# A two-layer graph network on one core: 78 node tiles instead of 57 are visited beside the first layer, with 40 products in one visit instead of two visits of 20

## The chip, the cores and the metric

The kernel runs on one core of one Trainium2 chip. The metric is the device time of one execution in microseconds (us), lower is better. The engines are named as in the profile: PE (TensorE, matrix products; PEld are its weight loads), DVE (VectorE), ACT (ScalarE), POOL (GpSimd, which issues the indirect gathers) and SP (SyncE, which issues most of the other transfers).

## The reference

There are 12500 nodes with 64 features and 400000 edges, sorted by target node. Two layers follow each other, each with a residual:

```python
h = relu(layernorm(x))
msg = silu(layernorm(concat(h[src], edge_attr) @ W1 + b1) * g1 + be1)   # layer one
msg = silu(msg @ W2 + b2)
agg = segment_sum(msg, dst)
x = x + layernorm(silu(concat(agg, h) @ Wu + bu))
h = relu(layernorm(x))
agg = segment_sum(h[src], dst)                                          # layer two
x = x + relu((h + agg) @ M1 + c1) @ M2 + c2
```

## The kernel before

**Layer one** goes over 391 blocks of 1024 edges. For a block, POOL gathers eight times 128 rows of the source nodes (line 747), PE multiplies the edge features (line 760), DVE adds both into `z` (line 1411), and a pipeline over later steps normalises, turns, multiplies and adds up per target node. Step j of an engine works on block j in one stage and on earlier blocks in the later ones; PE adds up block j - 14 (line 792) at the step that computes the edge products of block j + 1. Four blocks make a round: ACT squares a whole round at once (line 1321) and then issues the load of the source indices for the round after the next, which POOL needs before it can gather. A gather of block n waits for `z` of block n - 4, whose buffer it fills again.

**Layer two as products.** The sum over the neighbours is a product of a 12500 x 12500 count matrix with the node rows. While layer one runs, the kernel also builds that matrix: two units a step, by products of one-hot rows (PE line 1208, DVE lines 1480 and 1482, ACT copies lines 1333 and 1335), and SP stores them (lines 1145 and 1147) to two tables in device memory. For each of the 98 tiles of 128 target nodes, `etab` holds the counts for the first 40 of 100 source groups (2 halves of 640 KB) and `ltab` those for the other 60 (1920 KB). A tile needs 100 products of a 125 x 128 count block with a 125 x 192 block of node rows (three bf16 parts of 64 features).

**Visits.** The node rows of the first 40 groups (`hparts_early`) are ready when four of ten node updates are done, in the middle of layer one. From step 206 on, PE therefore "visits" the first 57 tiles beside layer one: SP loads one half of a tile's early counts into `early_counts[i % 2]` (line 1155), PE runs 20 products into one PSUM bank (line 1229), at the next step DVE adds the three parts (lines 1428, 1430, 1440), PE turns the sum (line 1238) and DVE adds it to the nodes (line 1437). 114 visits fill the 57 tiles, at steps 206 + 5i/3, rounded down. On PE a visit stands ahead of the step's sums (line 792), its edge products and its units. SP issues the load for the visit at step V in its own step V + 1, behind the stores of that step; SP's stores follow the units by four steps of its numbering, so that is when PE has finished about step V - 3.

**The second pass.** When layer one is over, `load_counts` loads each tile's counts into one of three buffers, and PE runs the products that are left (line 1779): 60 for a visited tile, 100 for another. DVE sums the parts of each tile, and the last stage is a small two-layer network over the nodes.

Every engine's order is the order of the Python code; there is no scheduler. `VISITED` and `visit_step` are the only tables that place the visits.

Of the kernel before, what the change touches and what calls it, by code (L numbers as in the profile page):

```python
# [16 lines left out]
def build_gnn(nc, x, src, dst, src_rows, dst_rows, dst_heads, head_cols, edge_quads, W1, b1, g1, be1, W2, b2, Wu, bu, gn, bn, M1, c1, M2, c2, out):  # L17
# [37 lines left out]
    TE = 2 * SHARE  # L55
    TL = T - TE
    KEPT = TE // UC
    VISITED = 57
    FIRST_FREE = [45 + 39 * k for k in range(PARTS - 1)]
    KC = COLS // 125  # L60
    KP = COLS // CHUNKS
# [9 lines left out]
    with ctx:  # L71
# [27 lines left out]
        def sem(name):  # L99
            return ctx.enter_context(nc.semaphore(name))  # L100
# [796 lines left out]
        c_st = [sem(f"stored_counts_written{k}") for k in range(STAGES)]  # L897
        low_numbers = ps[:, 7, 128:256]
        high_numbers = ps[:, 7, 256:256 + 2 * T]
        v_load = [sem(f"early_counts_loaded{k}") for k in range(2)]  # L900
        v_use = sem("early_products")
        v_one = sem("early_sum_steps")
        v_sum = sem("early_sums")
# [39 lines left out]
        def in_rounds(q):  # L943
# [24 lines left out]
        BEGIN = [FIRST_FREE[k] + WADD for k in range(PARTS - 1)]  # L968
        UPDATE_PIECES = 26
        UPDATE_BANK = (0, 2, 22, 24)  # L970
        visit_step = [BEGIN[KEPT - 1] + UPDATE_PIECES + 3 + 5 * i // 3 for i in range(2 * VISITED)]
        part_of_tile = [((d + 1) * GW - 1) // (UC * TP) for d in range(VISITED)]
        assert visit_step[-1] < BLOCKS + WSUM - 1
        assert all(visit_step[2 * d] > max(BEGIN[part_of_tile[d]] + UPDATE_PIECES, tile_step[d] + GPS + STORE)
                   for d in range(VISITED))

        def visit_at(e, j):
# [155 lines left out]
        with nc.Block() as block:  # L1133
            @block.sync
            def _(sp):
                def step(e, j):
                    s, n = lagged(e, j, 0)
                    if there(n):

                        wait(sp, g_ep, n - UN + 1)  # L1140
                        load_edges(sp, n, s, g_ea[s])
                    for u in units_at(e, j, STORE):
                        d, at = u // GPS, u % GPS * 2 * GP
                        wait(sp, c_copy, 4 * u + 4)
                        sp.dma_start(etab[d, :, :, at * SHARE:(at + 2 * GP) * SHARE].rearrange("s p k -> p s k"),
                                     stage[:, u % STAGES, 0:2 * GP * TE].rearrange("p (s k) -> p s k", s=2)).then_inc(c_st[u % STAGES], 16)
                        sp.dma_start(ltab[d, :, at * TL:(at + 2 * GP) * TL],
                                     stage[:, u % STAGES, 2 * GP * TE:2 * GP * T]).then_inc(c_st[u % STAGES], 16)
                    i = visit_at(e, j - 1)
                    if i is not None:  # L1150

                        for k in range(STAGES):
                            wait(sp, c_st[k], 32 * sum(u % STAGES == k for u in range((i // 2 + 1) * GPS)))
                        wait(sp, v_use, i - 1)
                        sp.dma_start(early_counts[i % 2], etab[i // 2, i % 2, :, :]).then_inc(v_load[i % 2], 16)
                    k, i = update_at(e, j - 6)
                    if i < UPDATE_PIECES:
                        update_sync(sp, k, i)
# [31 lines left out]
            def _(pe):  # L1190
# [29 lines left out]
                def visit(i):  # L1220

                    if i == 0:
                        wait(pe, u_hi, KEPT)
                        wait(pe, u_mid, KEPT)
                        wait(pe, u_low, KEPT)
                    wait(pe, v_load[i % 2], 16 * (i // 2 + 1))
                    wait(pe, v_sum, 2 * i)
                    for t in range(SHARE):
                        mm = pe.matmul(early_bank, early_counts[i % 2][0:TP, t:t + (GW - 1) * SHARE + 1:SHARE],
                                       hparts_early[:, i % 2 * SHARE + t, :, :].rearrange("p k f -> p (k f)"),  # L1230
                                       start=(t == 0), stop=(t == SHARE - 1))
                    mm.then_inc(v_use, 1)

                def turn_visit(i):
# [151 lines left out]
            def _(v):  # L1386
# [28 lines left out]
                def sums_added(e, j):  # L1415

                    s, n = lagged(e, j, WADD)
                    if there(n):
# [10 lines left out]
                            wait(v, v_one, 2 * i + 1)  # L1429
                            v.tensor_tensor(sums, sums, early_bank[:, F:2 * F], ALU.add).then_inc(v_one, 1)  # L1430
                        if turned is not None:
                            d = turned // 2
                            wait(v, v_turn, turned + 1)
                            wait(v, v_add, turned)
                            wait(v, u_cp, 4 * part_of_tile[d] + 4)
# [538 lines left out]
```

## Time and profile before

| | us |
|---|---|
| median of 3 runs | 7031.76 |
| lowest and highest | 6999.21 and 7039.21 |
| the profiled execution, its own time | 7024.96 |
| span of that execution, first to last instruction | 7023.1 |
| PE, DVE, ACT, POOL busy in it | 4007.1, 4001.2, 2429.8, 3100.1 |

The span is 1.9 us shorter than the profiled execution's time. Busy times are sums over stages that have different limits: the gathers and the pipeline of layer one, and the products of the second pass.

### The profile page before, as it was taken

The numbers are of one execution on the slowest core, as the hardware profiler recorded it, in microseconds if no ns is written. First come the engines' busy times: TensorE is split into PE (matmuls) and PEld (weight loads), VectorE is DVE, ScalarE is ACT, GpSimd is POOL, SyncE is SP. The second block draws the span as 40 slices with busy tenths as digits, with TensorE's granted clock in tenths as the row PEclk, the third lists the DMA queues.
The fourth block names the chain that finished last, engine by engine and source line by source line (L and its number), as shares of the span: only waits on it lengthen the run. The fifth ranks groups of instructions, "written<-read, shape, count | busy, mean of one in ns | idle before, by whom it ended". The sixth has DMA issues, their size and how long they took to land. (4 is left out here: it accounts for less than half of the span.)

```text
span 7023.1 us, 82630 instructions
## 1 busy us (share of the span) xinstructions
PE 4007.1 (57%) x26543; PEld 2978.7 (42%) x26543; DVE 4001.2 (57%) x6431; ACT 2429.8 (35%) x4851; POOL 3100.1 (44%) x3250
## 2 busy tenths in 40 slices
PE   6244445444544544455565565556555556669998
PEld 5122323332332333333344444444444444459995
DVE  6255556655665665566666666666666666741111
ACT  1033333443343344334334443434433344430002
POOL 4744554544555454455554545555555555300000
PEclk9577777777777777667777777777777777879999
DMA  2122223332232332223343433333433333359994
GB/s 81 41 79 75 81 73 84 83 82 77 82 86 78 85 86 79 74 81 85 106 116 107 119 110 108 116 112 112 117 113 105 114 115 111 116 187 385 396 394 147
DMA packets 633430, 842.06 MB, mean 120 GB/s; under 512 B 190391, under 2 KB 541624, under 8 KB 620074
## 3 DMA queue, kind: packets, MB, share of 16 engines
q1 hardware_dynamic: 517226, 729.18, 30.3%
q0 software_dynamic: 101664, 105.91, 8.3%
q8 instruction: 226, 3.70, 0.2%
q10 hardware_dynamic: 14112, 1.61, 0.2%
q14 instruction: 202, 1.65, 0.1%
HBM read 498.42 MB, written 337.93 MB: 119 GB/s over the span
## 5 line engine op out<-in xcount | busy, mean ns | idle before, releaser
L747 POOL DMA_INDIRECT gat<-layer_rows,idx x3128 | 2966.0, 948 | 2855.5 <-issue 1335.2
L1208 PE MATMUL ps<-node_buffers 128*128 128x200 bf16 x6272 | 995.6, 292 | 2364.0 <-ACT node_buffers L1335 1207.8
L1208 PEld LDWEIGHTS ps<-node_buffers 128*128 128x128 bf16 x6272 | 599.6, 110 | 3061.9 <-issue 2938.4
L1333 ACT ACTIVATE node_buffers<-ps 128x320 bf16<-128x320 f32 x1568 | 686.4, 438 | 3438.2 <-remote 2485.9
L1480 DVE TENSOR_TENSOR node_buffers<-ps,edge_buffers 128x1024 bf16<-128x1024 f32 x784 | 957.5, 1221 | 943.9 <-remote 586.4
L1482 DVE TENSOR_TENSOR node_buffers<-ps,edge_buffers 128x1600 bf16<-128x1600 f32 x784 | 1421.8, 1814 | 0.0
L1411 DVE TENSOR_TENSOR edge_buffers<-ps,gat 128x512 f32<-128x512 f32 x391 | 269.1, 688 | 1132.5 <-remote 978.8
L1335 ACT ACTIVATE node_buffers<-ps 128x480 bf16<-128x480 f32 x1568 | 887.2, 566 | 0.0
L773 PE MATMUL ps<-node_buffers,w2d 128*128 128x512 f32 x782 | 631.0, 901 | 65.9 <-issue 42.0
L1779 PE MATMUL ps<-edge_buffers,node_buffers 125*128 125x192 bf16 x7520 | 638.7, 247 | 26.0 <-PEq L1688 21.2
L1779 PEld LDWEIGHTS ps<-edge_buffers,node_buffers 125*128 125x128 bf16 x7520 | 634.8, 145 | 28.2 <-issue 21.6
L760 PE MATMUL ps<-w1e,edge_buffers 128*128 128x256 f32 x1564 | 465.8, 423 | 100.3 <-DVE edge_buffers L1411 67.0
L792 PE MATMUL ps<-one_hots,node_buffers 128*128 128x80 f32 x3128 | 480.6, 304 | 26.6 <-issue 20.1
L792 PEld LDWEIGHTS ps<-one_hots,node_buffers 128*128 128x128 f32 x3128 | 452.8, 222 | 38.8 <-issue 27.8
L767 PE MATMUL ps<-ident,node_buffers 128*128 128x128 f32 x1564 | 269.3, 291 | 152.7 <-issue 77.5
L760 PEld LDWEIGHTS ps<-w1e,edge_buffers 128*128 128x128 f32 x1564 | 296.7, 211 | 133.1 <-issue 101.8
L778 PE MATMUL ps<-ident,node_buffers 128*128 128x128 f32 x1564 | 323.6, 344 | 0.7 <-ACT node_buffers L787 0.7
L1352 ACT ACTIVATE node_buffers<-ps,gcol 128x512 f32<-128x512 f32 x391 | 306.2, 783 | 17.0 <-remote 17.0
L1892 ACT ACTIVATE node_buffers<-ps,c1col 128x500 f32<-128x500 f32 x50 | 31.2, 674 | 722.9 <-PE ps L1855 722.9
L783 ACT ACTIVATE node_buffers<-ps,b2col 128x512 f32<-128x512 f32 x391 | 270.6, 692 | 0.0
L1451 DVE TENSOR_TENSOR node_buffers<-edge_buffers,ps 128x512 f32<-128x512 f32 x391 | 265.4, 679 | 3.8 <-issue 0.2
L767 PEld LDWEIGHTS ps<-ident,node_buffers 128*128 128x128 f32 x1564 | 186.8, 149 | 188.5 <-issue 187.6
(198 smaller groups left out, 3560.2 us busy)
## 6 DMA issues: line engine op xcount, KB each, us to landing
stored_counts_late<-node_buffers SPq DMA_DIRECT2D x784, 240.0 KB
node_buffers<-stored_counts_late SPq DMA_DIRECT2D x98, 1920.0 KB, 10.4
stored_counts_early<-node_buffers SPq DMA_DIRECT2D x784, 160.0 KB
node_buffers<-stored_counts_early SPq DMA_DIRECT2D x114, 640.0 KB
node_buffers<-stored_counts_early SPq DMA_DIRECT2D x41, 1280.0 KB, 7.7
edge_buffers<-in_edge_quads SPq DMA_DIRECT2D x391, 128.0 KB
gat<-layer_rows,idx POOLq DMA_INDIRECT x3128
node_buffers<-in_x SPq DMA_DIRECT2D x5, 625.0 KB
```

The source lines that it names most:

```text
L747: pool.indirect_dma_start(out=gat[:, j, c, :], out_offset=None, in_=table[:, :], in_offset=bass.IndirectOffsetOnAxis(ap=idx[:, half, j, c: ...
L760: mm = pe.matmul(o[:, k * 4 * F:(k + 1) * 4 * F], ea[:, j, k, :], w1e[:, :], start=True, stop=True)
L767: mm = pe.transpose(o[:, k * 128:(k + 1) * 128], zn[:, j, 2 * k:2 * k + 2, :].rearrange("p c f -> p (c f)"), ident[:, :])
L773: return pe.matmul(mp[0][:, 0:PAIRS * 128], w2d[:, :], hT[:, j % 2, :], start=True, stop=True)
L778: mm = pe.transpose(mp[1][:, k * 128:(k + 1) * 128], msgT[:, half, k * 128:(k + 1) * 128], ident[:, :])
L792: mm = pe.matmul(to[:, 0:2 * WIN], rows_of[:, 2 * k:2 * k + 2, :].rearrange("p c f -> p (c f)"), oh[:, j, 2 * k:2 * k + 2, :].rearrange("p ...
L1208: mm = pe.matmul(tp[i // 2][:, i % 2 * 2 * T:(i % 2 + 1) * 2 * T], low_hot[:, u % PAIR_SLOTS, k, :], high_hot[:, u % PAIR_SLOTS, k, :], st ...
L1333: a.activation(to[:, part], of[:, :, :, 0:2 * TE].rearrange("p b i (s k) -> p b i s k", s=2), ACT.Copy).then_inc(c_copy, 1)
L1335: a.activation(to[:, part], of[:, :, :, 2 * TE:2 * T], ACT.Copy).then_inc(c_copy, 1)
L1480: v.tensor_tensor(low_hot[:, u % PAIR_SLOTS, :, :], per_tile(low_numbers, GP), bcast(low_key[:, b % 2, at], 128), ALU.is_equal).then_inc(c ...
L1482: v.tensor_tensor(high_hot[:, u % PAIR_SLOTS, :, :], per_tile(high_numbers, GP), bcast(high_key[:, b % 2, at], 2 * T), ALU.is_equal).then_ ...
L1779: mm = pe.matmul(wide[d % 2], of[:, at:at + (GW - 1) * n + 1:n], h.rearrange("p k f -> p (k f)"), start=(t == first), stop=(t == T - 1))
```

## The change

A visit now covers both halves of a tile: 40 products in one accumulation, with one sum, one turn and one addition behind it. 78 tiles are visited, at steps 206 + 5d/2 rounded down, which ends at step 398 (before: 394). Both buffers of `early_counts` belong to one visit, so SP loads both halves together and waits for all products of the visit before (`v_use`) instead of for those of the visit before that one. `load_counts` and the second pass follow `VISITED` by themselves: tiles 57 to 77 now need 60 products and 1920 KB there.

```diff
-    VISITED = 57
+    VISITED = 78
...
-        visit_step = [BEGIN[KEPT - 1] + UPDATE_PIECES + 3 + 5 * i // 3 for i in range(2 * VISITED)]
+        visit_step = [BEGIN[KEPT - 1] + UPDATE_PIECES + 3 + 5 * d // 2 for d in range(VISITED)]
...
-                            wait(sp, c_st[k], 32 * sum(u % STAGES == k for u in range((i // 2 + 1) * GPS)))
-                        wait(sp, v_use, i - 1)
-                        sp.dma_start(early_counts[i % 2], etab[i // 2, i % 2, :, :]).then_inc(v_load[i % 2], 16)
+                            wait(sp, c_st[k], 32 * sum(u % STAGES == k for u in range((i + 1) * GPS)))
+                        wait(sp, v_use, i)
+                        for half in range(2):
+                            sp.dma_start(early_counts[half], etab[i, half, :, :]).then_inc(v_load, 16)
...
-                    wait(pe, v_load[i % 2], 16 * (i // 2 + 1))
+                    wait(pe, v_load, 32 * (i + 1))
                     wait(pe, v_sum, 2 * i)
-                    for t in range(SHARE):
-                        mm = pe.matmul(early_bank, early_counts[i % 2][0:TP, t:t + (GW - 1) * SHARE + 1:SHARE],
-                                       hparts_early[:, i % 2 * SHARE + t, :, :].rearrange("p k f -> p (k f)"),
-                                       start=(t == 0), stop=(t == SHARE - 1))
+                    for t in range(TE):
+                        of, at = early_counts[t // SHARE], t % SHARE
+                        mm = pe.matmul(early_bank, of[0:TP, at:at + (GW - 1) * SHARE + 1:SHARE],
+                                       hparts_early[:, t, :, :].rearrange("p k f -> p (k f)"),
+                                       start=(t == 0), stop=(t == TE - 1))
                     mm.then_inc(v_use, 1)
...
-                            d = turned // 2
+                            d = turned
```

On PE, in the second step of the visited stretch, there stood a unit's products (L1208), the keys' turn (L1247), the turn of the first visit (L1238), a second visit of 20 products, the sums (L792), the edge products (L760) and a unit:

```order
L1208 MATMUL ps<-node_buffers 128x200 x4
L1247 MATMUL ps<-identb,edge_buffers 128x64 x2
L1238 MATMUL ps<-ident,edge_buffers 64x128
L1229 MATMUL ps<-edge_buffers,node_buffers 128x192 x20
L792 MATMUL ps<-one_hots,node_buffers 128x80 x4
L760 MATMUL ps<-w1e,edge_buffers 128x256 x2
L1208 MATMUL ps<-node_buffers 128x200 x4
```

At the same place of the changed kernel (two lines further down in its source) the step has no visit, and the next one follows a step later with 40:

```order
L1249 MATMUL ps<-identb,edge_buffers 128x64 x2
L1240 MATMUL ps<-ident,edge_buffers 64x128
L792 MATMUL ps<-one_hots,node_buffers 128x80 x4
L760 MATMUL ps<-w1e,edge_buffers 128x256 x2
L1209 MATMUL ps<-node_buffers 128x200 x4
L767 MATMUL ps<-ident,node_buffers 128x128 x4
L1209 MATMUL ps<-node_buffers 128x200 x4
L778 MATMUL ps<-ident,node_buffers 128x128 x4
L1209 MATMUL ps<-node_buffers 128x200 x4
L773 MATMUL ps<-node_buffers,w2d 128x512
L1209 MATMUL ps<-node_buffers 128x200 x4
L1231 MATMUL ps<-edge_buffers,node_buffers 128x192 x40
```

The products come in fewer and longer runs, and a visit's turn no longer shares a step with the next visit. On SP, at the first loads of the visited stretch, the loads (L1155) stood between the stores of a step (L1145, L1147) and the edge load of the next (L811), at three of five steps:

```order
L1155 DMA node_buffers<-stored_counts_early 128x2560
L811 DMA edge_buffers<-in_edge_quads 128x256
L1145 DMA stored_counts_early<-node_buffers 128x2x320
L1147 DMA stored_counts_late<-node_buffers 128x960
L1145 DMA stored_counts_early<-node_buffers 128x2x320
L1147 DMA stored_counts_late<-node_buffers 128x960
L1155 DMA node_buffers<-stored_counts_early 128x2560
```

In the changed kernel they stand at two of five steps and in pairs:

```order
L1156 DMA node_buffers<-stored_counts_early 128x2560 x2
L811 DMA edge_buffers<-in_edge_quads 128x256
L1145 DMA stored_counts_early<-node_buffers 128x2x320
L1147 DMA stored_counts_late<-node_buffers 128x960
L1145 DMA stored_counts_early<-node_buffers 128x2x320
L1147 DMA stored_counts_late<-node_buffers 128x960
L811 DMA edge_buffers<-in_edge_quads 128x256
L1145 DMA stored_counts_early<-node_buffers 128x2x320
L1147 DMA stored_counts_late<-node_buffers 128x960
L1145 DMA stored_counts_early<-node_buffers 128x2x320
L1147 DMA stored_counts_late<-node_buffers 128x960
L1156 DMA node_buffers<-stored_counts_early 128x2560 x2
```

The place behind which a load stands has not moved, only its size and what it waits for.

## Rows read from the trace of the kernel before

**Rows 1.** Stretches: length, busy (count) of PE, PEld, DVE, ACT, POOL; clock, DMA share, GB/s.
```profile
1129.80:3295.00 2165.20, 1051.09 (x5499) 715.19 (x5498) 1316.38 (x1925) 836.84 (x1684) 1083.91 (x1143) 0.72 0.30 82
3449.90:5971.60 2521.70, 1476.25 (x8828) 1053.73 (x8828) 1667.22 (x2720) 1017.11 (x2045) 1310.09 (x1381) 0.77 0.39 112
```
**Rows 2.** Line 1779 (second pass) in stretches: PE and PEld, clock, DMA share, GB/s.
```profile
6275.50:6564.00 288.50, 285.86 (x3364) 283.12 (x3362) 1.00 0.98 380
...
6576.30:6911.00 334.70, 334.70 (x4004) 333.93 (x4002) 1.00 0.95 379
```
**Rows 3.** Line 1411 (one a block) in two stretches: DVE (count), clock, DMA share, GB/s.
```profile
1129.80:3295.00 2165.20, 96.14 (x140) 0.72 0.30 82
3449.90:5971.60 2521.70, 117.28 (x170) 0.77 0.39 112
```
**Rows 4.** Timeline of one round: start, us, engine, line, tiles, count, idle before and releaser.
```profile
4501.91 0.94 POOL L747 DMA_INDIRECT gat<-layer_rows,idx  x1 [11.85 <-DMA idx<-in_src]
...
4508.14 1.88 PE L1229 MATMUL ps<-edge_buffers,node_buffers 125*128 125x192 bf16 x20 [0.47 <-issue]
...
4510.73 1.07 PE L760 MATMUL ps<-w1e,edge_buffers 128*128 128x256 f32 x4
...
4520.67 0.95 POOL L747 DMA_INDIRECT gat<-layer_rows,idx  x1 [0.30 <-issue]
4524.61 0.69 DVE L1411 TENSOR_TENSOR edge_buffers<-ps,gat 128x512 f32<-128x512 f32 x1 [10.49 <-remote]
4526.09 0.94 POOL L747 DMA_INDIRECT gat<-layer_rows,idx  x1 [4.47 <-DVE edge_buffers L1411]
...
4530.24 1.82 PE L1229 MATMUL ps<-edge_buffers,node_buffers 125*128 125x192 bf16 x20
...
4532.40 0.23 SPq L1155 DMA_DIRECT2D node_buffers<-stored_counts_early  x1
...
4532.78 1.07 PE L760 MATMUL ps<-w1e,edge_buffers 128*128 128x256 f32 x4
...
4534.83 0.94 POOL L747 DMA_INDIRECT gat<-layer_rows,idx  x1 [0.30 <-issue]
4537.65 0.69 DVE L1411 TENSOR_TENSOR edge_buffers<-ps,gat 128x512 f32<-128x512 f32 x1 [2.10 <-remote]
4540.75 0.94 POOL L747 DMA_INDIRECT gat<-layer_rows,idx  x1 [4.98 <-issue]
...
4557.50 1.81 PE L1229 MATMUL ps<-edge_buffers,node_buffers 125*128 125x192 bf16 x20
...
4560.35 0.94 POOL L747 DMA_INDIRECT gat<-layer_rows,idx  x1 [9.90 <-DMA idx<-in_src]
```
**Rows 5.** What SP waited for, 3449.9 to 5971.6: total us, times, longest.
```profile
SPq L1145 <- ACT node_buffers L1335: 1508.6, 231, 27.2
```
**Rows 6.** Groups of one visit, 3449.9 to 5971.6: count, busy us, mean ns, idle before.
```profile
L1229 PE MATMUL ps<-edge_buffers,node_buffers 125*128 125x192 bf16 x2040 | 217.2, 269 | 22.8 <-issue 16.1 <-DVE cT L833 6.6
L1238 PE MATMUL ps<-ident,edge_buffers 128*64 128x128 f32 x102 | 32.6, 319 | 24.0 <-issue 15.6 <-DVE edge_buffers L1440 4.3 <-DVE cT L833 4.0
L1437 DVE TENSOR_TENSOR cT<-cT,ps 64x128 f32<-64x128 f32 x102 | 28.0, 275 | 0.3 <-issue 0.3
L1430 DVE TENSOR_TENSOR edge_buffers<-edge_buffers,ps 128x64 f32<-128x64 f32 x102 | 22.5, 221 | 3.6 <-DVE edge_buffers L1428 0.2
```
**Rows 7.** Transfers of early counts: KB each, us from issue to landing.
```profile
node_buffers<-stored_counts_early SPq DMA_DIRECT2D x114, 640.0 KB
node_buffers<-stored_counts_early SPq DMA_DIRECT2D x41, 1280.0 KB, 7.7
```
**Rows 8.** PE's timeline behind the last gather.
```profile
6149.96 2.26 PE L1229 MATMUL ps<-edge_buffers,node_buffers 125*128 125x192 bf16 x20
...
6167.44 1.04 PE L792 MATMUL ps<-one_hots,node_buffers 128*128 128x80 f32 x8
...
6181.18 1.04 PE L792 MATMUL ps<-one_hots,node_buffers 128*128 128x80 f32 x8
```

More of the change, by code:

```diff
@@ L899, in build_gnn @@
         high_numbers = ps[:, 7, 256:256 + 2 * T]
-        v_load = [sem(f"early_counts_loaded{k}") for k in range(2)]
+        v_load = sem("early_counts_loaded")
         v_use = sem("early_products")
@@ L970, in build_gnn @@
         UPDATE_BANK = (0, 2, 22, 24)
-        visit_step = [BEGIN[KEPT - 1] + UPDATE_PIECES + 3 + 5 * i // 3 for i in range(2 * VISITED)]
+        visit_step = [BEGIN[KEPT - 1] + UPDATE_PIECES + 3 + 5 * d // 2 for d in range(VISITED)]
         part_of_tile = [((d + 1) * GW - 1) // (UC * TP) for d in range(VISITED)]
         assert visit_step[-1] < BLOCKS + WSUM - 1
-        assert all(visit_step[2 * d] > max(BEGIN[part_of_tile[d]] + UPDATE_PIECES, tile_step[d] + GPS + STORE)
+        assert all(visit_step[d] > max(BEGIN[part_of_tile[d]] + UPDATE_PIECES, tile_step[d] + GPS + STORE)
                    for d in range(VISITED))
```

## The prediction, made before the changed kernel ran

> **What bounds the kernel now.** I read the busy times in stretches first, because the changed products leave one stretch and enter another. In the second pass PE is busy without a gap: 56 tiles of 60 products take 288.5 us, which is 5.15 us a tile, and 40 tiles of 100 take 334.7 us, which is 8.37 us a tile, all at the granted clock 1.00 (2.4 GHz) [rows 2]. The transfer engines are nearly full there too (0.98 and 0.95), and both bounds scale with the same 40 products and 1280 KB, so it does not matter which is the harder one. What a tile loses there, the span loses.
>
> Layer one is another case. In the stretch with visits PE works 1476 of 2522 us, DVE 1667 and POOL 1310 [rows 1]: no engine is full, so the pace comes from a chain that goes through several. The rows of one round show it [rows 4]. POOL starts at 4501.9, when the source indices have landed, and gathers two blocks without a break until 4521.6. PE has issued its visit at 4508.1 and the next block's edge products at 4510.7, but `z` runs only at 4524.6, 3.0 us after POOL's last gather, and the releaser is not one that the profile can name ("remote"). POOL starts again 0.8 us after that `z`, ends at 4535.8, and the next `z` comes 1.9 us later, although PE had the edge products out at 4533.9. Then POOL gathers from 4540.8 and waits for the next indices at 4560.4. Why PE's work is not seen as done before the gathers end, I cannot tell from the rows. What they tell is that, in the first two gaps of the round, edge products were issued 12.8 and 3.8 us before `z`: a visit that stands ahead of them lies beside gathers.
>
> The pace by itself says the same. 140 blocks before the visits start took 2165.2 us, 15.47 us a block; 170 blocks with visits took 2521.7 us, 14.83 us a block [rows 3]. Twelve products a block were added (three visits of 20 in five steps), and the blocks became no longer.
>
> **The change, part by part.**
>
> *Second pass.* Tiles 57 to 77, 21 of them, go from 100 to 60 products and lose the 1280 KB of early counts. 8.37 - 5.15 = 3.22 us each, 21 x 3.22 = **67.5 us** less [rows 2]. Nothing hides it: PE is busy 334.7 of 334.7 us.
>
> *Layer one, the steps with gathers (up to 389).* Before, 111 visits of 20 products stood there, 2220 products; now 74 of 40, 2960, which is 740 more. One product costs 217.2 / 2040 = 0.106 us of PE [rows 6], so 79 us more of PE. Against that stand 37 fewer tails of a visit: one copy and two additions of about 0.22 us, one addition of 0.275 us, and a turn of 0.319 us, together 1.25 us [rows 6] or 46 us. If every bit of this were on the path, layer one would be 79 - 46 = 33 us longer. If all of it lies beside the gathers, it costs nothing. The round speaks for the second: the extra 20 products of a visit take about 1.8 us [rows 4], less than the 12.8 and the 3.8 us of the two gaps. Near the indices there is less room (POOL waits 9.9 us for them, so whatever delays ACT's squares counts), and a visit in the step before them may show. A uniform pattern puts a quarter of the visits into each of the round's four steps, so I take a quarter of 33: **8 us** more.
>
> *The end of layer one (steps 390 to 404).* There is no gather to lie beside. Before, three visits of 20 stood there (391, 392, 394), now four of 40 (391, 393, 396, 398): 100 more products. A visit of 20 took 2.26 us at 6149.96 and 1.82 us elsewhere [rows 4, 8], so 9 to 11 us, and one more tail of 1.25 us, of which part lies under DVE: **10 us** more.
>
> *The loads.* They issue from the same place in SP's order, two at a time. One load of 1280 KB takes 7.7 us to land, in the second pass where the transfer engines are full [rows 7]; in layer one they are at 0.39 [rows 1], so I take 7.7 us as the upper price. The new part is the wait. SP reaches the load of the visit at step V when PE is about to begin step V - 2, and the visit before is at V - 2 or V - 3. In every second case SP then waits for that visit's products, up to some 4 us. Behind it in SP's queue stand the edge load of block V + 2, needed three steps later, and the stores of the units of step V - 2, which on PE stand behind the same visit and cannot be ready earlier. SP spends 1508.6 us of the stretch waiting for just these copies [rows 5], so the wait takes the place of one it had. From the issue two steps are left until the products: 2 x 14.8 - 4 = 26 us against 7.7. In the end of layer one two steps are 13.7 us (6167.4 to 6181.2 [rows 8]), less 4 for the longer visit, still over 7.7. I cost the loads at **nothing**; without this cover each us of lateness costs 78 us.
>
> Here the Trainium skill speaks against the change: its first page, "Trainium Kernel Development and Optimization", section "Best Practices", says to double-buffer so that transfers overlap with work, and the changed kernel gives up its second buffer for the visits. By that rule alone each visit would bear its load, 78 x 7.7 = 600 us, an estimate. The rows put 26 us of other work between the two, which is why I don't follow it; a part of it is the third rival.
>
> *Sum.* -67.5 + 8 + 10 = -49.5. The profiled execution took 7024.96 us, so the forecast is **6975 us**. The median of the three runs is 7031.76, 7 us above the profiled one, and they spread over 40 us (0.57%); within 0.5%, or 35 us, is about what a measurement of this kernel cannot tell from no change.
>
> **The rivals.**
>
> 1. *The added products are exposed in layer one.* For it: PE is busy 59% of that stretch, and edge products stand behind the visit in PE's order, so `z` of that block is later by the visit. Against it: the pace with visits is no slower than without. Time: -67.5 + 33 + 10 = -24.5, so 7000 us, no difference that can be told.
>
> 2. *The rounds get shorter still.* From 0 to 12 products a block the pace went down by 0.64 us [rows 3]; the granted clock went from 0.72 to 0.77 with it [rows 1]. If the 4 more products a block (16 in place of 12) did the same in proportion, that is 0.21 us over 185 blocks or 39 us, in place of the 8 us: -67.5 - 39 + 10 = -96.5, so 6928 us. Against it: PE's other work took 1051 / 140 = 7.51 us a block before and (1476 - 217) / 170 = 7.41 us with visits, 0.1 us less, so the clock alone does not explain the 0.64, and the earlier rounds may differ for another reason.
>
> 3. *The loads come late (slower).* The place is line 1155: SP stands there for the visit before, and if it comes to that place a step later than I read it (it waits up to 27.2 us for one copy [rows 5]), one step is left for 7.7 us of transfer and the steps are not all of 14.8 us: POOL's runs and `z` come in gaps from 11 to 22 us. PE then waits with everything behind it. If the 39 visits that are two steps after the last wait 3 us each, that is 117 us: 6975 + 117 = 7092 us. It decides from a mean lateness of 1.1 us a visit (85 / 78) on: from there the kernel is slower by over 0.5%. Against it: a load of 640 KB issued at 4532.4 was used at 4557.5, 25 us later [rows 4].
>
> **How the numbers follow.** I give the forecast 0.55 (its own range, from nothing exposed in layer one to half of the 33 us: 6967 to 6985), rival 1 0.22, rival 2 0.10, rival 3 0.13. Faster by over 0.5%: forecast and rival 2, 0.65. Within 0.5%: rival 1, and a mild rival 3, 0.23. Slower: 0.12. The range goes from rival 2 to beyond rival 1, 6922 to 7030; rival 3 lies outside.
>
> **What would show it.** The second pass should have 78 tiles at 5.15 us and 20 at 8.37 us, and end 67 us sooner after its start; that step is the surest. The blocks up to 389 should keep 14.8 us, within 0.2; 15.0 would be rival 1 (33 / 185 = 0.18 us a block), 14.6 rival 2. PE's 40 products should follow one another without waiting for a load; if line 1231 shows idle time ended by a transfer, it is rival 3. `z` should still come 2 to 3 us after a run of gathers in two of the round's gaps. My forecast is wrong if the round's lock between gathers and PE changes with the place of the visits, because that lock, which I don't understand, is what hides them.

## The result and the profile after

The changed kernel took 7119.57 us (median of 10 executions, 7100.06 to 7147.07) against 7038.78 us (10 executions, 6963.42 to 7080.34) of the kernel before on the same chip: a ratio of 1.0128, with a 95% interval of 1.0093 to 1.0163. It is slower by 81 us, where 49.5 us less were forecast. A few executions fall in a slower state; every ratio in this document leaves them out, which of the six of tiles57_in40 below leaves three. The profiled execution took 7142.95 us, with a span of 7141.2 us.

Where the time went is read first from where each stage begins and ends. These rows give, for `z` and for the products of the second pass, the count, the durations and the first and last start, first before and then after:

```profile
L1411 DVE TENSOR_TENSOR edge_buffers<-ps,gat x391: 677/691/694, 209.4 to 6106.8; 128x512 f32<-128x512 f32 x196
L1779 PE MATMUL ps<-edge_buffers,node_buffers x7520: 243/246/372, 6267.7 to 6911.0; 125*128 125x192 bf16 x198
```
```profile
L1413 DVE TENSOR_TENSOR edge_buffers<-ps,gat x391: 677/691/693, 210.5 to 6252.7; 128x512 f32<-128x512 f32 x196
L1781 PE MATMUL ps<-edge_buffers,node_buffers x6680: 243/246/376, 6422.1 to 6994.4; 125*128 125x192 bf16 x197
```

The last `z` comes 145.9 us later than before. From it to the second pass lie 169.4 us (before 160.9), the second pass takes 572.3 us (before 643.3), and from its last product to the end there are 146.8 us (before 112.1). So +146 + 8.5 - 71 + 34.7 = +118 us, the difference of the two spans.

The stretches that answer to [rows 1] and [rows 3], all lines first and then line 1413, which is line 1411 of before (length, busy time and count of PE, PEld, DVE, ACT and POOL, clock, DMA share, GB/s):

```profile
1125.90:3297.20 2171.30, 1057.89 (x5507) 718.96 (x5505) 1315.38 (x1922) 836.98 (x1687) 1076.63 (x1139) 0.72 0.30 81
3449.40:6106.20 2656.80, 1572.32 (x9474) 1144.10 (x9474) 1643.70 (x2584) 1015.46 (x2045) 1306.84 (x1381) 0.77 0.39 115
```
```profile
1125.90:3297.20 2171.30, 96.17 (x140) 0.72 0.30 81
3449.40:6106.20 2656.80, 117.10 (x170) 0.77 0.39 115
```

Ahead of the visits nothing changed: 2171.3 / 140 = 15.51 us a block against 15.47, and the 170 blocks begin at the same time, 3449.4. They then take 15.63 us a block in place of 14.83 [rows 3]: 135 of the 146 us are here. No engine is full (PE 1572 of 2657 us), and the mean granted clock is the 0.77 of before, so most of the time is in waits.

The second pass gained what it should. Here are 78 tiles of 60 products, and behind them nearly 20 of 100, line 1781 alone:

```profile
6422.00:6822.00 400.00, 396.84 (x4651) 393.81 (x4652) 0.99 0.97 381
6832.20:6994.40 162.20, 162.20 (x1943) 161.85 (x1941) 1.00 0.91 365
```

78 tiles in 400 us are 5.13 us each, and 1943 products in 162.2 us are 8.35 us a hundred [rows 2].

The last stage is the same code and no part of the change, but in this execution PE was granted 0.68 there, and before 0.96 (the first row is before, the second after):

```profile
6911.00:7023.10 112.10, 81.09 (x404) 37.14 (x402) 21.99 (x55) 45.70 (x75) 0.00 (x0) 0.96 0.25 58
```
```profile
6994.40:7141.20 146.80, 113.98 (x404) 51.04 (x402) 21.98 (x55) 46.95 (x75) 0.00 (x0) 0.68 0.20 44
```

It fell to 0.50 (1.2 GHz) for a part of the stage, directly behind the second pass at the full 2.4 GHz, and cost 35 us. Several kernels below with the same 78 tiles and 40 products had 0.95 or more there, and their stage took 110 to 112 us, so it does not always come with the change (the one-load run had 0.60); without these 35 us the spans differ by 83 us, close to the 81 us of the medians.

What is late in the visited stretch is in the waits of DVE and POOL (us in total, times, longest). Before, 3449.9 to 5971.6:

```profile
DVE edge_buffers L1411 <- remote: 560.8, 104, 12.1
POOL gat L747 <- DVE edge_buffers L1411: 250.1, 60, 7.1
DVE edge_buffers L1411 <- PE ps L760: 46.4, 23, 4.2
```

After, 3449.4 to 6106.2:

```profile
POOL gat L747 <- DVE edge_buffers L1413: 362.0, 58, 16.2
DVE edge_buffers L1413 <- PE ps L760: 358.3, 63, 14.6
DVE edge_buffers L1413 <- remote: 180.6, 50, 11.5
```

Before, `z` waited for edge products 46 us in all, never longer than 4.2 us; most of its waits were the unnamed ones ("remote"), and most of these ended 1.5 to 3.5 us behind a run of gathers. Now it waits 358 us for edge products, up to 14.6 us at a time, and POOL, which may not gather before that `z`, waits 112 us more. One visit shows how. The timeline of PE, POOL and `z` in the changed kernel, with two of PE's weight loads (start, us, line, count, idle before):

```profile
4419.36 0.73 PE L1209 MATMUL ps<-node_buffers 128*128 128x200 bf16 x4 [1.08 <-issue]
4420.81 5.34 PE L1231 MATMUL ps<-edge_buffers,node_buffers 125*128 125x192 bf16 x32 [0.71 <-issue]
...
4426.82 0.24 PE L1231 MATMUL ps<-edge_buffers,node_buffers 125*128 125x192 bf16 x1 [0.67 <-issue]
...
4431.02 0.32 PE L1231 MATMUL ps<-edge_buffers,node_buffers 125*128 125x192 bf16 x1 [1.85 <-issue]
4432.05 0.95 POOL L747 DMA_INDIRECT gat<-layer_rows,idx  x1 [0.30 <-issue]
4432.42 0.32 PE L1231 MATMUL ps<-edge_buffers,node_buffers 125*128 125x192 bf16 x1 [1.08 <-issue]
4433.13 0.15 PEld L1231 LDWEIGHTS ps<-edge_buffers,node_buffers 125*128 125x128 bf16 x1 [1.25 <-issue]
4433.82 0.32 PE L1231 MATMUL ps<-edge_buffers,node_buffers 125*128 125x192 bf16 x1 [1.08 <-issue]
4434.53 0.15 PEld L1231 LDWEIGHTS ps<-edge_buffers,node_buffers 125*128 125x128 bf16 x1 [1.25 <-issue]
4435.22 0.32 PE L1231 MATMUL ps<-edge_buffers,node_buffers 125*128 125x192 bf16 x1 [1.08 <-issue]
4435.92 0.48 PE L1231 MATMUL ps<-edge_buffers,node_buffers 125*128 125x192 bf16 x2 [0.38 <-issue]
4436.19 1.89 PE L792 MATMUL ps<-one_hots,node_buffers 128*128 128x80 f32 x8
4437.87 1.99 PE L760 MATMUL ps<-w1e,edge_buffers 128*128 128x256 f32 x4
...
4439.90 0.69 DVE L1413 TENSOR_TENSOR edge_buffers<-ps,gat 128x512 f32<-128x512 f32 x1 [12.52 <-PE ps L760]
...
4441.38 0.94 POOL L747 DMA_INDIRECT gat<-layer_rows,idx  x1 [8.38 <-DVE edge_buffers L1413]
```

32 products go out without a pause. Then, while POOL still gathers, one product follows each 1.4 to 2.1 us: PE waits for nothing that the profile can name ("issue"), and a product is two instructions, a weight load and a matmul, so it is mostly one instruction per 0.70 us. When the gathers end at 4433.0, four products, the sums and the edge products are still to come, and `z` runs at 4439.9, 6.9 us behind the gathers in place of 3.0 [rows 4]. Not all of these 3.9 us are late products: the granted clock was 0.50 (1.2 GHz) from 4436.0 to 4440.0, behind ten microseconds in which PE issued slowly, and the sums and edge products took 1.89 and 1.99 us, where [rows 4]'s round, at 1.00, took 1.04 and 1.07. The same slow issue happens before the change, but to other work. PE in the round of [rows 4], behind its visit:

```profile
4509.85 1.04 PE L792 MATMUL ps<-one_hots,node_buffers 128*128 128x80 f32 x8
...
4511.64 0.51 PE L1208 MATMUL ps<-node_buffers 128*128 128x200 bf16 x4
4513.21 0.27 PE L767 MATMUL ps<-ident,node_buffers 128*128 128x128 f32 x1 [1.07 <-issue]
4514.60 0.27 PE L767 MATMUL ps<-ident,node_buffers 128*128 128x128 f32 x1 [1.12 <-issue]
4516.02 0.37 PE L767 MATMUL ps<-ident,node_buffers 128*128 128x128 f32 x1 [1.15 <-issue]
```

Twenty products, eight rows of sums, four of edge products and four of a unit had gone out at full pace, and only the rows behind them (line 767), which nobody at `z` waits for, came at 1.4 us each.

Counted over all visits of the changed kernel: no product up to the 32nd started more than 0.6 us after the one ahead of it; among the 33rd to the 40th, 98 did, 122 us together, in 23 of the 78 visits. In the visits of 20 of the kernel before there is none. The groups of PE in the stretch show it too; first the two lines of before that [rows 6] does not have, then three of after (idle time before them, and what ended it):

```profile
L792 PE MATMUL ps<-one_hots,node_buffers 128*128 128x80 f32 x1360 | 191.5, 287 | 1.4 <-issue 1.2
L760 PE MATMUL ps<-w1e,edge_buffers 128*128 128x256 f32 x680 | 190.7, 402 | 12.9 <-issue 12.9
```
```profile
L1231 PE MATMUL ps<-edge_buffers,node_buffers 125*128 125x192 bf16 x2720 | 287.3, 265 | 104.0 <-issue 99.3 <-DVE cT L833 4.5
L792 PE MATMUL ps<-one_hots,node_buffers 128*128 128x80 f32 x1360 | 227.6, 305 | 112.6 <-issue 111.1 <-DVE cT L833 1.3
L760 PE MATMUL ps<-w1e,edge_buffers 128*128 128x256 f32 x680 | 225.1, 458 | 11.9 <-issue 11.5
```

Ahead of the edge products PE had 16.1 + 1.2 + 12.9 = 30 us of idle time that ended with "issue", and now has 222 us. The same sums and edge products are also 70 us busier (227.6 + 225.1 us in place of 191.5 + 190.7). An edge product takes 0.38 us at the full clock and 0.8 us at half of it, and behind the visits of this stretch 78 of 272 took over 0.6 us, where before 2 of 408 did; the mean clock hides this. No run separates what the clock costs from what the slow issue costs. Length alone is not slow: the second pass issues 60 products in a row without a pause (396.84 of 400 us busy), and POOL gathers nothing there.

### The profile page after: what moved, and what is told of

It is laid out like the page before. It is cut to its first block and busy times, and to the rows that moved or that the text cites. A ratio compares the mean times of both kernels' runs of the same rounds, so it can differ in the third digit from the quotient of the medians.

```text
span 7141.2 us, 82184 instructions
## 1 busy us (share of the span) xinstructions
PE 4088.4 (57%) x26507; PEld 3032.2 (42%) x26507; DVE 3975.9 (56%) x6287; ACT 2428.6 (34%) x4851; POOL 3092.0 (43%) x3250
## 5 line engine op out<-in xcount | busy, mean ns | idle before, releaser
L773 PE MATMUL ps<-node_buffers,w2d 128*128 128x512 f32 x782 | 604.8, 866 | 97.6 <-ACT node_buffers L1048 49.6
L792 PE MATMUL ps<-one_hots,node_buffers 128*128 128x80 f32 x3128 | 520.0, 313 | 146.6 <-issue 137.3
L1781 PE MATMUL ps<-edge_buffers,node_buffers 125*128 125x192 bf16 x6680 | 566.9, 247 | 26.1 <-PEq L1690 20.5
L1781 PEld LDWEIGHTS ps<-edge_buffers,node_buffers 125*128 125x128 bf16 x6680 | 563.2, 145 | 28.2 <-issue 20.8
L760 PE MATMUL ps<-w1e,edge_buffers 128*128 128x256 f32 x1564 | 504.3, 451 | 99.1 <-DVE edge_buffers L1413 66.7
L792 PEld LDWEIGHTS ps<-one_hots,node_buffers 128*128 128x128 f32 x3128 | 482.7, 230 | 175.3 <-issue 161.3
L1231 PE MATMUL ps<-edge_buffers,node_buffers 125*128 125x192 bf16 x3120 | 328.8, 265 | 113.6 <-issue 108.9
L760 PEld LDWEIGHTS ps<-w1e,edge_buffers 128*128 128x128 f32 x1564 | 318.3, 226 | 144.3 <-issue 108.0
L1231 PEld LDWEIGHTS ps<-edge_buffers,node_buffers 125*128 125x128 bf16 x3120 | 303.6, 149 | 126.8 <-issue 120.5
```

What stands on the lines that cost most here:

```text
L760: mm = pe.matmul(o[:, k * 4 * F:(k + 1) * 4 * F], ea[:, j, k, :], w1e[:, :], start=True, stop=True)
L773: return pe.matmul(mp[0][:, 0:PAIRS * 128], w2d[:, :], hT[:, j % 2, :], start=True, stop=True)
L792: mm = pe.matmul(to[:, 0:2 * WIN], rows_of[:, 2 * k:2 * k + 2, :].rearrange("p c f -> p (c f)"), oh[:, j, 2 * k:2 * k + 2, :].rearrange("p ...
L1231: mm = pe.matmul(early_bank, of[0:TP, at:at + (GW - 1) * SHARE + 1:SHARE], hparts_early[:, t, :, :].rearrange("p k f -> p (k f)"), start=( ...
L1781: mm = pe.matmul(wide[d % 2], of[:, at:at + (GW - 1) * n + 1:n], h.rearrange("p k f -> p (k f)"), start=(t == first), stop=(t == T - 1))
```

## The experiments

My theories in the first four runs were A, the number of products; B, the run of 40 in one step; and C, loads that come late. Each ratio is to the kernel before on the same chip. That kernel's median was 6974 us in the first four runs, 7033 in the next four, then 6965 and 6946, so times and paces are not compared across these groups.

| run | ratio | 95% interval |
|---|---|---|
| changed kernel | 1.0128 | 1.0093 to 1.0163 |
| tiles57_in40 | 1.0155 | 1.0097 to 1.0213 |
| tiles78_in20 | 0.9930 | 0.9897 to 0.9963 |
| tiles78_one_load | 1.0129 | 1.0083 to 1.0175 |
| tiles78_odd | 1.0021 | 0.9990 to 1.0052 |
| tiles78_narrow | 1.0081 | 1.0048 to 1.0114 |
| tiles78_edges_first | 1.0325 | 1.0282 to 1.0369 |
| tiles78_even | 1.0081 | 1.0045 to 1.0118 |
| tiles78_in20_edges_first | 1.0248 | 1.0200 to 1.0296 |
| tiles78_wide20 | 0.9895 | 0.9848 to 0.9942 |
| tiles78_odd_early | 1.0023 | 0.9987 to 1.0059 |
| tiles78_in20_sums_last | 0.9929 | 0.9894 to 0.9964 |
| tiles78_edges_between | 1.0050 | 1.0019 to 1.0081 |

**One half of the change alone: 57 tiles, each in one visit of 40** (from the changed kernel).

```diff
-    VISITED = 78
+    VISITED = 57
...
-        visit_step = [BEGIN[KEPT - 1] + UPDATE_PIECES + 3 + 5 * d // 2 for d in range(VISITED)]
+        visit_step = [BEGIN[KEPT - 1] + UPDATE_PIECES + 3 + 10 * d // 3 for d in range(VISITED)]
```

> 57 tiles as before, but each in one visit of 40 products (steps 206 + 10d/3), so 12 products a block as before and the second pass of before. Theory A (the amount: each product beside layer one costs its PE time, whatever the grouping): pace 14.9 us a block between 3449.9 and 5971.6 us, ratio to the kernel before 1.00 within 0.5%. Theory B (the run of 40 in one step is what costs) and theory C (the paired loads and their wait for the visit before cost): 57 of the 78 dear visits are there, so 57/78 of the 137 us that layer one lost, +100 us, ratio 1.014, pace 15.4.

1.0155, of three executions: with exactly the products of before, merely in runs of 40, the kernel is slower by 1.0 to 2.1%. Theory A falls.

**The other half alone: 78 tiles, in two visits of 20** (from the kernel before).

```diff
-    VISITED = 57
+    VISITED = 78
...
-        visit_step = [BEGIN[KEPT - 1] + UPDATE_PIECES + 3 + 5 * i // 3 for i in range(2 * VISITED)]
+        visit_step = [BEGIN[KEPT - 1] + UPDATE_PIECES + 3 + 5 * i // 4 for i in range(2 * VISITED)]
```

> 78 tiles, each in two visits of 20 products (156 visits at steps 206 + 5i/4) with the loads of 640 KB and the waits of before: 16 products a block and the second pass of the changed kernel. Theory A: pace 15.6 us a block as in the changed kernel, ratio to the kernel before 1.01. Theories B and C: pace about 14.9, the 67 us of the second pass are kept, less some 10 at the end of layer one: ratio 0.992.

6924.43 us, 0.993: 49 us faster than before, and faster than both kernels. The same 3120 products cost layer one almost nothing when they come in twenties: of the 67 to 71 us of the second pass some 20 are lost. `z` waits for edge products little more than before the change, although PE has a good deal of slow issue at these products themselves (3376.8 to 5945.0):

```profile
L760 PE MATMUL ps<-w1e,edge_buffers 128*128 128x256 f32 x681 | 209.9, 417 | 112.3 <-issue 111.8
```
```profile
DVE edge_buffers L1411 <- PE ps L760: 58.1, 29, 4.4
```

**The loads: only the first visit loads; the other 77 run on the same counts** (from the changed kernel).

```diff
-                        for half in range(2):
-                            sp.dma_start(early_counts[half], etab[i, half, :, :]).then_inc(v_load, 16)
+                        if i == 0:
+                            for half in range(2):
+                                sp.dma_start(early_counts[half], etab[i, half, :, :]).then_inc(v_load, 16)
...
-                    wait(pe, v_load, 32 * (i + 1))
+                    wait(pe, v_load, 32)
```

> The changed kernel with one load of early counts, for the first visit, and none for the other 77, whose products run on the counts of tile 0 (so 77 visited tiles get wrong sums); every product, sum and addition is there. Theories A and B (PE's time): as the changed kernel, ratio to the kernel before 1.012, pace 15.6. Theory C (loads): pace 14.9 or less, ratio 0.99.

1.0129 against 1.0128: without 154 of the 156 loads, no time comes back that the intervals can tell. Some 49 us of this run's profiled execution are the last stage at a clock of 0.60 (159.5 us in place of 110), so a few us of gain may hide there; but its last `z` comes 101 us later than that of tiles78_in20 on the same chip. Theory C, which gave 0.99, falls.

**The place in the round: visits of 40 at odd steps only, and its mirror at even steps** (from the changed kernel; the mirror has 244 in place of 245).

```diff
-        visit_step = [BEGIN[KEPT - 1] + UPDATE_PIECES + 3 + 5 * d // 2 for d in range(VISITED)]
+        visit_step = [245 + 2 * d for d in range(VISITED)]
```

> The changed kernel with its 78 visits of 40 at the odd steps from 245 to 399 only, so at the second and fourth step of a round, 20 products a block over 154 steps. If the place in the round decides (visits at the third step of a round were followed by blocks of 18 to 28 us, at the others by 13 to 25 in place of 9 to 22): the blocks of the third step go back to about 12.5 us, ratio 1.000 to 1.005. If only the amount counts (theory A): as the changed kernel, ratio 1.012.

> The changed kernel with its 78 visits at the even steps 244, 246 to 398, the mirror of the run with odd steps (245 to 399), which took 1.002 of the kernel before; nothing is left out. Theory S, the step's place in the round counts (in the changed kernel the block after a visit in step 0 of a round was about 4 us longer, in step 2 two to thirteen, in steps 1 and 3 about 3): 1.008 to 1.020. Theory D, the odd steps were cheaper because the visits began later and stood two steps apart at least, never near each other: 0.998 to 1.006 as there.

1.0021 and 1.0081. A third run put the odd visits 20 steps earlier (`225 + 2 * d`):

> The changed kernel with its 78 visits of 40 at the odd steps 225, 227 to 379; nothing is left out. The odd steps from 245 on took 1.002, the even ones 1.008, the changed kernel's spread over all steps 1.013 of the kernel before. Theory S, the place in the round counts, odd steps are the cheaper ones wherever they begin: 0.997 to 1.005. Theory D, the odd run was cheaper because it began later: 1.006 to 1.013.

1.0023, as the odd steps from 245. So it is not the late beginning that makes odd steps cheaper (theory D falls for them). Odd looks cheaper than even, and even cheaper than the changed kernel, but in both pairs the intervals touch. What these runs do show is that slow issue does not rank the three: the odd run has more late products in its visits than the changed kernel (166 against 98) and loses less, and the even run has next to none (5, 4 us together) and still stands 0.018 above the 0.990 that the second pass alone would give. In the even run something other than late products holds up layer one. What it is, and what an equal distance of two steps, or steps 1 and 3 of the round, save, is not settled.

**PE's time or PE's instructions: 38 of the 40 products with 64 columns in place of 192** (from the changed kernel).

```diff
-                        mm = pe.matmul(early_bank, of[0:TP, at:at + (GW - 1) * SHARE + 1:SHARE],
-                                       hparts_early[:, t, :, :].rearrange("p k f -> p (k f)"),
+                        ks = 3 if t in (0, TE - 1) else 1
+                        mm = pe.matmul(early_bank[:, 0:ks * F], of[0:TP, at:at + (GW - 1) * SHARE + 1:SHARE],
+                                       hparts_early[:, t, 0:ks, :].rearrange("p k f -> p (k f)"),
```

> The changed kernel, but 38 of the 40 products of a visit run on the high parts alone, 64 columns in place of 192 (the middle and low parts of these 38 are left out). The number and the place of PE's instructions stay. Theory T, the time that the products take on PE counts: a visit of 40 is then no longer than one of 20, and layer one gets back most of what it lost, 0.992 to 1.001 of the kernel before. Theory I, the number of PE's instructions counts, because PE issues only one in about 0.7 us while POOL's gathers run one behind another: nothing changes, 1.009 to 1.014.

1.0081, just below the range of I, and well above that of T. With 2816 columns a visit in place of 7680 at most about a fifth of the loss went away (the two intervals overlap): from the 0.990 that the second pass alone would give, 0.018 remain of 0.023. The groups of PE, 3489.2 to 6124.6, have the slow issue unchanged (99.3 and 111.1 us in the changed kernel), and `z` waits for edge products as long as there:

```profile
L792 PE MATMUL ps<-one_hots,node_buffers 128*128 128x80 f32 x1360 | 239.2, 312 | 114.0 <-issue 113.9
...
L1232 PE MATMUL ps<-edge_buffers,node_buffers 125*128 125x64 bf16 (+1 forms) x2720 | 204.1, 234 | 116.8 <-issue 112.6 <-DVE cT L833 3.8
```
```profile
DVE edge_buffers L1414 <- PE ps L760: 351.7, 68, 14.0
```

**The counterpart: 20 products of 256 columns in place of 40 of 192, at the same 78 steps** (from the changed kernel).

```diff
-                    for t in range(TE):
-                        of, at = early_counts[t // SHARE], t % SHARE
-                        mm = pe.matmul(early_bank, of[0:TP, at:at + (GW - 1) * SHARE + 1:SHARE],
-                                       hparts_early[:, t, :, :].rearrange("p k f -> p (k f)"),
-                                       start=(t == 0), stop=(t == TE - 1))
+                    for t in range(SHARE):
+                        of, at = early_counts[t % 2], t
+                        mm = pe.matmul(ps[:, 6, 128:128 + 4 * F].rearrange("p (a c) -> p a c", a=2),
+                                       of[0:TP, at:at + (GW - 1) * SHARE + 1:SHARE],
+                                       hparts_early[:, 2 * t:2 * t + 2, 0:2, :].rearrange("p a k f -> p a (k f)"),
+                                       start=(t == 0), stop=(t == SHARE - 1))
```

> The changed kernel at the same 78 steps, but a visit is 20 products of 256 columns in place of 40 of 192 (so half of the products is left out and the rest computes on other columns): half of PE's instructions, two thirds of the columns. Theory T, PE's time for the columns counts: by the columns (5120 a visit, against 7680 in the changed kernel at 1.013 and 2816 in the narrow run at 1.008) it should stand between these two, 1.007 to 1.012 of the kernel before. Theory I, the number of PE's instructions in one step counts: a visit is then as cheap as one of 20, of which there are only 78: 0.985 to 0.996.

0.9895: more columns than the narrow run, but half of its instructions, and the whole gain of the second pass is there. In 3358.7 to 5915.1 the slow issue is gone, and so is the wait of `z`:

```profile
L792 PE MATMUL ps<-one_hots,node_buffers 128*128 128x80 f32 x1360 | 202.9, 299 | 10.9 <-issue 10.7 <-DVE cT L833 0.2
L1231 PE MATMUL ps<-edge_buffers,node_buffers 125*128 125x256 bf16 x1360 | 185.1, 298 | 14.9 <-issue 13.4 <-DVE cT L833 1.6
```
```profile
DVE edge_buffers L1414 <- PE ps L760: 55.1, 32, 4.6
```

At these 78 steps, then, the number of instructions in one run is paid, not their columns. Nor is it PE's time as a whole: visits, sums and edge products together keep PE busy for 676 us in the narrow run, 592 us in the wide one, and 698 us in the version with twenties, which loses almost nothing.

**The order in the step.** Three runs moved the edge products. In the first, they stand ahead of the 40 products (from the changed kernel), and the same was done to the version with twenties:

```diff
                         if i is not None:
+                            edges(e, j + EARLY)
                             visit(i)
...
-                    edges(e, j + EARLY)
+                    if visit_at(e, j) is None:
+                        edges(e, j + EARLY)
```

> The changed kernel, but in the 78 steps with a visit PE issues the next block's edge products ahead of the visit in place of behind it and the sums; nothing is left out. Theory P, the visit of 40 is dear because the edge products, and so z and POOL's next gathers, stand behind it: z comes back to its time, 0.992 to 1.003 of the kernel before. Theory Q, whatever stands behind 40 products in one step is late, the sums and the edge products of the step after too: 1.008 or more.

> 78 tiles with two visits of 20, which took 0.993 of the kernel before, but in the 156 steps with a visit PE issues the next block's edge products ahead of the visit; nothing is left out. Theory P (what stands ahead of the edge products is paid): 0.985 to 0.991. Theory H (a visit of 20 fills time in which PE would wait for z and for the gathers, so that putting it behind the edge products wastes that time): 0.994 to 1.005.

1.0325 and 1.0248. Theory P, which would simply put the visit behind the edge products, falls by far. In the run with 40 (3461.9 to 6260.9) the edge products are in time, but the sums now come late, and DVE, which adds them to the nodes (line 829) and has `z` in the same order of work, waits for them:

```profile
DVE cT L829 <- PE ps L792: 323.6, 33, 22.6
```

Neither in the kernel before nor in the changed one has line 829 a wait for the sums in this stretch. By the code an edge product may also not start before the `z` of the block before; the rows of this run show no wait of line 760 for it. The first late product is here the 29th and not the 33rd, which would fit the eight instructions of edge products ahead of the visit; but in other runs with visits of 40 and nothing ahead of them it was the 30th or 31st, so this shift is not clear. In the third run the edge products stand between the first 20 and the last 20 (its `visit` takes the range of its products; here its call):

```diff
-                            visit(i)
+                            visit(i, range(SHARE))
+                            edges(e, j + EARLY)
+                            visit(i, range(SHARE, TE))
...
-                    edges(e, j + EARLY)
+                    if visit_at(e, j) is None:
+                        edges(e, j + EARLY)
```

> The changed kernel, but in the 78 steps with a visit PE issues 20 products, then the next block's edge products, then the other 20 products and the sums. Nothing is left out. Theory C, the edge products must be among the first 62 or so instructions: they are, at 40 to 48, so 0.994 to 1.004 of the kernel before. Theory H, whatever stands behind the edge products is late, because these wait for z: between the changed kernel (1.013) and the run with the edge products ahead of all 40 (1.033), so 1.010 to 1.030.

1.0050, between the two ranges and nearer to C. The edge products are in time again, but POOL still waits for `z` (3338.0 to 5996.2):

```profile
POOL gat L747 <- DVE edge_buffers L1417: 389.6, 62, 13.3
DVE edge_buffers L1417 <- PE ps L760: 25.1, 21, 3.0
```

So the second half of a visit, ahead of the edge products, is one part of the loss (0.008 of the 0.023), and what stands behind them now pays another. The last run gave the version with twenties the order visit, edge products, sums:

```diff
                         if i is not None:
                             visit(i)
+                            edges(e, j + EARLY)
...
-                    edges(e, j + EARLY)
+                    if visit_at(e, j) is None:
+                        edges(e, j + EARLY)
```

> 78 tiles with two visits of 20 (0.993 of the kernel before), but in the 156 steps with a visit PE issues the visit, then the next block's edge products, then the sums of the step (the sums stood between them). Nothing is left out. Theory C, the count of PE's instructions ahead of the edge products is what is paid (40 of the visit, 16 of the sums, 8 of the edge products stand at the border of about 62 that go out without a pause): the edge products come inside it, 0.985 to 0.991. Theory H, the sums must not stand behind the edge products, because these wait for z: 0.996 or more.

0.9929, the same as without the move (0.993): neither theory's range holds it. With visits of 20 it does not matter whether the sums stand ahead of the edge products or behind them.

**What ranks the runs, and what does not.** The late products of all visits (over 0.6 us after the one ahead), and of the stretch of 170 blocks the idle time that ended with "issue" and the busy time, both summed over visits, sums and edge products:

| run | ratio | late products | "issue" us | busy us |
|---|---|---|---|---|
| tiles78_wide20 | 0.9895 | 0 | 27 | 592 |
| tiles78_in20 | 0.9930 | 0 | 134 | 698 |
| kernel before (57 tiles) | 1 | 0 | 30 | 599 |
| tiles78_odd | 1.0021 | 166 | 379 | 772 |
| tiles78_even | 1.0081 | 5 | 55 | 701 |
| tiles78_narrow | 1.0081 | 103 | 236 | 676 |
| changed kernel | 1.0128 | 98 | 222 | 740 |

The runs with 78 tiles and 20 products a visit, ahead of the edge products, keep the gain, and every run with 40 loses it: that is shown. Neither the slow issue nor the busy time alone puts the runs with 40 in order.

## Why the prediction was wrong

- **The second pass** was right: 67.5 us less forecast, 71 us measured in the profiled executions; 5.13 and 8.35 us a tile against 5.15 and 8.37.
- **The steps with gathers** are the step that failed. I took 8 us and measured 146 us (135 in the 170 blocks of the stretch). The sentence that failed is "the extra 20 products of a visit take about 1.8 us [rows 4], less than the 12.8 and the 3.8 us of the two gaps". I took the pace of the first 20 products for that of the next 20. The runs show in its place that 40 products in one step delay `z` where 20 do not: it waited 358 us for edge products in place of 46. Beside gathers some of the products from the 33rd on take 1.4 to 2.1 us each, and the sums and edge products come late with them, often at half the clock. That this slow issue is the whole of the 146 us is not shown: the even run loses 0.018 almost without it. The 12.8 us were no free time either: in the first 5 us of them PE issued slowly.
- **The bound of that step** was wrong too. Rival 1 priced it from PE's busy time and said 33 us if all was exposed. The narrow run has PE busier than the wide one by some 80 us and is slower by 0.019, some 130 us, while the run in twenties is busier than both and loses almost nothing; so no sum over busy times could bound it.
- **The end of layer one**: 10 us forecast, 8.5 us measured between the last `z` and the second pass.
- **The loads at nothing**: right as far as the run with one load can tell. Line 1231 has no idle time ended by a transfer, so rival 3, whose 7092 us lie nearest to the result, is not what happened. The Trainium skill, "Trainium Kernel Development and Optimization", section "Best Practices", asks for double-buffering so that transfers overlap with work; here no cost of giving the second buffer up can be told: 1.0128 with all loads, 1.0129 with those of the first visit alone.
- **Rival 2**, shorter rounds: wrong, they grew by 0.80 us a block.
- Of the signs that I named, the pace of 15.63 in place of 14.8 showed the miss, and so did the last sentence: the lock between gathers and PE, which I did not understand, was what the change touched. A part of it that the rows show is a slow issue on PE beside gathers, and it stood in the trace of before, in the four rows of line 767 behind the visit that I had passed over.
- The version with 78 tiles in twenties gave 49 us, the number of the sum. That is partly luck: its interval goes from 26 to 72 us, and the sum had counted 37 tails of a visit fewer, where this version has more. It does bear out that the gain of the second pass can be kept.

## What to carry to other kernels

When work is put ahead of something on the critical path of an engine, count its instructions, not only its busy time, and look in the trace for the pace at which that engine issues while the other engines do what they do there; an "issue" gap in rows that nobody waits for today can be the price of work put ahead of the path tomorrow. Two visits of 20 with two tails cost less here than one of 40 with one tail, so a longer run that saves overhead is to be tried in both lengths. A mechanism that stands clearly in one stretch of a trace is to be checked against all runs before the whole loss is put down to it: here the run with even steps lost time almost without it. An engine's free time beside another's work may not be usable time.

## What the runs showed of the hardware

While POOL issues indirect gathers one behind another, PE at times falls to one instruction per 0.70 us, whether a product has 192 columns or 64, until the gathers end or up to 3.5 us longer. In the two places shown above it got out 36 and 40 products with their weight loads at an even pace before that (4 + 32 after, 4 + 20 + 8 + 4 + 4 before), but the other runs give no fixed number of this kind. A steadier count begins at the first gather of a run (gathers that start less than 3 us apart): in the 14 traces of this case, two or more steps of 0.64 to 0.76 us in a row first came 420 times in such a run, never behind fewer than 99 of PE's weight loads and matmuls in it, and in nine cases of ten behind 104 to 134. None of the 1685 steps of this kind lies elsewhere. Not every run of gathers with that many instructions shows them. Without gathers, 60 products in a row showed no pause.

What limits the issue no run shows, nor whether it is there when no profile is recorded. The Trainium skill, "Perfetto Trace Analysis", section "Tensor Engine Instruction (MATMUL, LD_WEIGHTS)", says that the sequencer pushes a decoded instruction into a hardware wait queue and is then ready for the next one. A queue filled ahead, and a slow sequencer behind it, would look like these rows, but no queue is seen in them. That the gathers cause it is argued from where the slow steps stand and from the second pass; a kernel with fewer gathers was not tried.
